# Rows of the LSTM's three hidden-state buffers 136 instead of 128 bytes apart, with two other buffers moved

## The chip, the cores and the metric

The kernel runs on one core of a Trainium2 chip. Its time is that of the device, in microseconds, as the median of several runs. The core's engines are TensorE (PE, whose weight loads are shown as PEld), VectorE (DVE), ScalarE (ACT), GpSimd (POOL) and SyncE (SP, which starts the transfers). They run beside each other and wait for each other by semaphores. On-chip memory has 128 partitions; an offset in the code, in KB, is one within each partition.

## The reference, cut to what is computed

64 sequences of 128 positions with 128 features pass two graph layers (a product with a weight matrix, one with the adjacency matrix, relu). Then four LSTMs follow, with p = 1, 2, 3, 4: each cuts the positions into windows of p, runs p steps over each window and writes the last hidden state to the window's last position. The sum with the input is normalised. A second network and a normalisation of the same form follow.

```python
h = relu(einsum('ts,bsh->bth', adj, x @ Wg0 + bg0))
h = relu(einsum('ts,bsh->bth', adj, h @ Wg1 + bg1))
for p in range(1, 5):
    nw = T // p
    wins = h[:, :nw * p, :].reshape(B * nw, p, Hd)
    last = lstm_last(Wih[p - 1], Whh[p - 1], bih[p - 1], bhh[p - 1], wins)
    h = h.at[:, arange(nw) * p + (p - 1), :].set(last.reshape(B, nw, Hd))
x = layernorm(x + h)
...
agg = einsum('nm,bmd->bnd', A_hat, x)
h = relu(batchnorm(agg @ W1.T + b1, g1, be1))
out = batchnorm(h @ W2.T + b2, g2, be2)
x = layernorm(x + out)
```

## The kernel before

Features lie on the partitions. The first stage works on 16 groups of 4 sequences (512 columns), in four rounds of four groups. It computes the two graph layers and, in their pauses, the LSTM of p = 1, which has one step per position. Every LSTM product is done in split arithmetic: the operand and the weights are each cut into a high and a low part, and `split_products` (lines 330, 331 and 334) issues three matmuls per gate: low weights on high data, high weights on high data, high weights on low data. Each has a weight load of its own. The graph layers leave their result in `g_hi` and `g_lo`.

The hidden states lie in three buffers: `hT` (the full number), `h_hi` and `h_lo` (its parts). Their shape is [128, 2, 128, 32]: two halves of 32 sequences each, 128 positions, and the 32 sequences of a half side by side. So a row is 32 numbers, 128 bytes, and positions are 128 bytes apart. VectorE writes them in the first stage group by group, 4 numbers in each of 128 rows (`one_full` line 743, `one_hi` line 748, `one_lo` line 752, with `group_at`). Groups 8 to 15 go to the second half.

The second stage runs the windows of p = 2, 3 and 4. One window step handles 16 windows (14 for p = 3) by 32 sequences, 512 (448) columns. `windows(buf, p, half, i, j)` picks position j of each window: 16 or 14 rows of 32 numbers, p rows apart. TensorE multiplies these rows of `h_hi` and `h_lo` by the input weights (3 gates by 3 products for j = 0, otherwise 4 by 3), and, from the second step of a window on, `hs_hi` and `hs_lo` by the recurrent weights (4 by 3 products). `hs_hi` and `hs_lo` are packed: 512 numbers side by side. The order of the steps is written out by hand in `SLOTS`: two chains (slots 0 and 1) take turns, each with four PSUM banks. Per step ScalarE applies sigmoid and tanh to the gates (line 529) and tanh to the cell (line 586). VectorE forms the cell (lines 803 to 810) and the hidden state (line 823), then its parts (lines 836, 838). The last step of a window of p = 2 or 3 goes back to `hT`, `h_hi` and `h_lo` as rows; all others go to `hbuf`, `hs_hi` and `hs_lo`. For p = 4 the last state is added to the input in `x_res` (line 834), and the other positions of `hT` in `add_early` (line 844). There are 8 steps for each j of p = 2, 6 for each of p = 3 and 4 for each of p = 4, 50 in all.

The third stage transposes `x_res` in TensorE (line 422), normalises, and runs the second network. It reads none of the three buffers.

All large buffers are placed by hand in one arena of 198 KB with `at(name, offset, ...)`, several in the same place one after the other. The raw LSTM weights `lw_raw` (14 KB) arrive by two transfers near the start; GpSimd cuts them into `lw_hi` and `lw_lo` (lines 315 and 317) and counts `lw_ready` up to 7. VectorE waits for `lw_ready` to be 7 ahead of its first window step, which writes where `lw_raw` lay.

Of the kernel before, what the change touches and what calls it, by code (L numbers as in the profile page):

```python
# [5 lines left out]
F32 = mybir.dt.float32  # L6
F32R = mybir.dt.float32r
# [4 lines left out]
P = 128  # L12
B = 64
T = 128
GB = 4
NT = GB * T
G = B // GB
Q = 4
ITERS = G // Q
HB = B // 2  # L20
HC = 2
EPS = 1e-5
SIG_I, SIG_F, TANH_G, SIG_O = range(4)
# [75 lines left out]
def build(nc, xT_d, xs_d, mats_d, lw_d, vecs_d, out_d):  # L99
    ctx = ExitStack()  # L100
    with ctx:
# [6 lines left out]
        def at(name, off_kb, shape, dt=F32):  # L108

            size = 4  # L110
            for n in shape[1:]:
                size *= n
            assert off_kb * KB + size <= arena_bytes, name
            return nc.alloc_sbuf_tensor_at(name, shape, dt, offset=start + off_kb * KB)

        def sb(name, shape, dt=F32):
            return ctx.enter_context(nc.sbuf_tensor(name, shape, dt))

        hT = at("hT", 0, [P, 2, T, HB])
        h_hi = at("h_hi", 32, [P, 2, T, HB], F32R)  # L120
        h_lo = at("h_lo", 64, [P, 2, T, HB], F32R)
        xt_in = at("xt_in", 96, [P, Q, NT])
        ynat = at("ynat", 104, [P, Q, NT])
        h1T = at("h1T", 112, [P, Q, NT])
        g_hi = at("g_hi", 120, [P, Q, NT], F32R)
        g_lo = at("g_lo", 190, [P, Q, NT], F32R)
        lw_hi = at("lw_hi", 128, [P, 7, 512], F32R)
        lw_lo = at("lw_lo", 142, [P, 7, 512], F32R)
        gi = at("gi", 156, [P, 2, NT])
        gf = at("gf", 160, [P, 2, NT])  # L130
        gg = at("gg", 164, [P, 2, NT])
        go = at("go", 168, [P, 2, NT])
        cell = at("cell", 172, [P, 2, NT])
        anorm = at("anorm", 172, [P, P])
        lw_raw = at("lw_raw", 176, [P, 7, 512])
        hbuf = at("hbuf", 176, [P, 2, NT])
        hs_hi = at("hs_hi", 180, [P, 2, NT], F32R)
        hs_lo = at("hs_lo", 184, [P, 2, NT], F32R)

        x_res = at("x_res", 96, [P, 2, T, HB])  # L140
        x1 = at("x1", 0, [P, B, P])
        h1 = at("h1", 32, [P, HC, G * NT])
        aggT = at("aggT", 190, [P, Q, NT])
        hr = at("hr", 128, [P, Q, HC, NT])
        outT = at("outT", 96, [P, G * NT])

        mats = sb("mats", [P, NMAT * P + 2 * HC * P])
        vecs = sb("vecs", [P, V_END])
        wg0, bg0, adjT, adj, wg1, bg1 = (mats[:, k * P:(k + 1) * P] for k in range(NMAT))
        w1T = mats[:, NMAT * P:(NMAT + HC) * P].rearrange("p (h c) -> p h c", h=HC)  # L150
        w2T = mats[:, (NMAT + HC) * P:].rearrange("p (h c) -> p h c", h=HC)
        lbias = sb("lbias", [P, 4, 4])
# [5 lines left out]
        lnsm = sb("lnsm", [P, 2, 8, Q * GB])  # L158
        st1 = sb("st1", [P, HC, G, 6])
        st2 = sb("st2", [P, G, 6])  # L160
# [4 lines left out]
        def sem(name):  # L165
            return ctx.enter_context(nc.semaphore(name))
# [5 lines left out]
        ident_step, lw_hi_ready, lw_ready = sem("ident_step"), sem("lw_hi_ready"), sem("lw_ready")  # L172
# [47 lines left out]
        def group_at(buf, n):  # L220

            return buf[:, n // 8, :, n % 8 * GB:(n % 8 + 1) * GB]
# [5 lines left out]
        def by_batch(ap):  # L228

            return ap.rearrange("p (t k) -> p t k", k=GB)  # L230

        def column(buf, b):

            return buf[:, b // HB, :, b % HB]

# [5 lines left out]
        def wb(ap, p):  # L241
            return ap[:, 0:WIN[p] * HB].rearrange("p (w b) -> p w b", b=HB)

# [279 lines left out]
        def _(act):  # L523
# [50 lines left out]
            def window_step(s, k):  # L574
                w = win[s]
                p, _, _, j = STEPS[s][k]
                n = WIN[p] * HB
                if k == 0:
                    act.wait_ge(one.h_full, G)
                elif j == 0:  # L580
                    act.wait_ge(w.h_full, k)
                for c, g in enumerate(gates_of(j)):
                    act.wait_ge(w.gate_done, gates_before(s, k) + c + 1)
                    gate(gbuf[g][:, s, 0:n], bank[4 * s + c][:, 0:n], p, g, w.gate_read)
                act.wait_ge(w.cell_ready, k + 1)
                nc.scalar.activation(gg[:, s, 0:n], cell[:, s, 0:n], ACT.Tanh).then_inc(w.tanh_ready, 1)  # L586
# [95 lines left out]
        def _(dve):  # L682
# [56 lines left out]
                                ALU.mult).then_inc(one.cell_ready, 1)  # L739

            def one_full(n):
                dve.wait_ge(one.tanh_ready, n + 1)
                V.tensor_tensor(group_at(hT, n), by_batch(go[:, n % 2, :]), by_batch(gg[:, n % 2, :]),  # L743
                                ALU.mult).then_inc(one.h_full, 1)
# [17 lines left out]
            def in_turn(n, others):  # L762

                for step in (one_cell, one_full, one_hi, one_lo):
                    step(n)
                    if others:
                        others.pop(0)()
                for other in others:
                    other()
# [103 lines left out]

            first_ln = Steps(dve, ln_step)

            dve.wait_ge(lw_ready, 7)
            left = None
            for s, k in turns():
                if (s, k) == (1, NSTEP - 1):
# [138 lines left out]
```

## Time and profile before

| | us |
|---|---|
| median of 3 runs | 446.9 (446.24 to 447.14) |
| the profiled execution's own time | 446.37 |
| its span, first to last instruction | 444.4 |
| TensorE busy (matmuls) | 414.0, 93% |
| VectorE busy | 335.1, 75% |
| ScalarE busy | 302.3, 68% |
| GpSimd busy | 13.6, 3% |

Busy times overlap, and matmuls follow each other faster than one lasts: in a row of the timeline the second column is how long one took, and the distance of two starts is what it costs TensorE. A group of instructions has the mean duration of one. The mean granted clock of TensorE is 0.987 of 2.4 GHz.

### The profile page before, as it was taken

The page shows a single profiled execution, that of the slowest core. Times are in us where ns is not written, and L with a number is a line of the kernel's source. Part 1 is how long each engine was busy: PE and PEld are TensorE (multiplying, and loading weights), DVE is VectorE, ACT ScalarE, POOL GpSimd, SP SyncE. Part 2 cuts the span into 40 slices and gives each one's busy share as a digit, 9 for nine tenths or more (in the row PEclk, how much of TensorE's full clock was granted, in tenths as well). Part 3 has the DMA queues.
Part 4 walks back from the last instruction along what each step waited for, and adds up shares of the span by engine and source line. Part 5 has one row for each costly group of instructions (what it writes and reads, how often), then busy time and mean ns, then how long its engine had stood idle before and what let it go on. Part 6 is the DMA issues. An engine that isn't in the chain of part 4 may idle for free.

```text
span 444.4 us, 5702 instructions
## 1 busy us (share of the span) xinstructions
PE 414.0 (93%) x2082; PEld 329.6 (74%) x2082; DVE 335.1 (75%) x725; ACT 302.3 (68%) x530; POOL 13.6 (3%) x20
## 2 busy tenths in 40 slices
PE   8999999997999999999999999999289998998891
PEld 8998999976787789989888887888266653443671
DVE  5687777767778778686876878887757877687986
ACT  1566666687767777676766656764568995991995
POOL 2810000000000000000000000000000000000000
PEclk9999999999999999999999999999799999999997
DMA  8230200018000000000000000000000000000135
GB/s 317 100 96 1 96 2 0 1 25 354 0 0 2 1 0 1 0 1 0 1 1 0 2 0 1 0 1 1 0 0 2 1 1 0 0 0 0 70 121 189
DMA packets 5642, 15.44 MB, mean 35 GB/s; under 512 B 752, under 2 KB 752, under 8 KB 5232
## 3 DMA queue, kind: packets, MB, share of 16 engines
q1 hardware_dynamic: 5472, 14.83, 8.9%
q8 instruction: 16, 0.26, 0.2%
q10 hardware_dynamic: 144, 0.26, 0.2%
q14 instruction: 10, 0.08, 0.1%
HBM read 10.90 MB, written 4.19 MB: 34 GB/s over the span
## 4 chain that ended last, share of the span: by engine, by line
PE 74%; DVE 12%; ACT 11%; issue 1%; DMA 1%; ACTq 0%; DVEq 0%
PE bank L330 16%; PE bank L331 16%; PE bank L334 16%; PE bank L338 10%; PE bank L502 6%; PE bank L456 6%; PE bank L441 3%; ACT x L674 2%; DVE lnst L852 2%; PE bank L422 2%; DVE cell L738 1%; DVE hT L743 1%; ACT gi L529 1%; ACT gg L544 1%; ACT outT L659 1%
## 5 line engine op out<-in xcount | busy, mean ns | idle before, releaser
L330 PE MATMUL bank<-h_hi,lw_lo 128*128 128x512 f32 (+1 forms) x182 | 71.3, 392 | 3.2 <-ACT go L529 3.0
L331 PE MATMUL bank<-h_hi,lw_hi 128*128 128x512 f32 (+1 forms) x182 | 70.6, 388 | 0.0
L334 PE MATMUL bank<-h_lo,lw_hi 128*128 128x512 f32 (+1 forms) x182 | 70.6, 388 | 0.0
L586 ACT ACTIVATE gg<-cell 128x512 f32<-128x512 f32 (+1 forms) x50 | 30.6, 613 | 47.7 <-DVE cell L810 35.5
L529 ACT ACTIVATE gi<-bank,lbias 128x512 f32<-128x512 f32 (+1 forms) x66 | 44.1, 668 | 7.9 <-PE bank L334 6.3
L331 PE MATMUL bank<-hs_hi,lw_hi 128*128 128x512 f32 (+1 forms) x128 | 48.9, 382 | 0.0
L330 PE MATMUL bank<-hs_hi,lw_lo 128*128 128x512 f32 (+1 forms) x128 | 48.9, 382 | 0.0
L334 PE MATMUL bank<-hs_lo,lw_hi 128*128 128x512 f32 (+1 forms) x128 | 48.7, 380 | 0.0
L529 ACT ACTIVATE go<-bank,lbias 128x512 f32<-128x512 f32 (+1 forms) x66 | 44.6, 676 | 0.0
L529 ACT ACTIVATE gg<-bank,lbias 128x512 f32<-128x512 f32 (+1 forms) x66 | 44.3, 671 | 0.0
L330 PEld LDWEIGHTS bank<-h_hi,lw_lo 128*128 128x128 f32 x182 | 34.2, 188 | 12.1 <-ACT go L529 3.2
L334 PEld LDWEIGHTS bank<-h_lo,lw_hi 128*128 128x128 f32 x182 | 34.2, 188 | 6.8
L331 PEld LDWEIGHTS bank<-h_hi,lw_hi 128*128 128x128 f32 x182 | 34.2, 188 | 6.2
L823 DVE TENSOR_TENSOR hbuf<-go,gg 128x512 f32<-128x512 f32 (+1 forms) x36 | 24.1, 668 | 19.6 <-ACT gg L586 19.6
L529 ACT ACTIVATE gf<-bank,lbias 128x512 f32<-128x512 f32 (+1 forms) x32 | 21.3, 665 | 20.9 <-PE bank L334 20.9
L852 DVE BATCH_NORM_STATS2 lnst<-bank 128x6 f32<-128x128 f32 x128 | 27.1, 281 | 8.3 <-PE bank L422 6.2
L338 PE MATMUL bank<-mats,ynat 128*128 128x128 f32 x256 | 30.5, 275 | 0.0
L338 PEld LDWEIGHTS bank<-mats,ynat 128*128 128x128 f32 x256 | 30.1, 192 | 0.6
L502 PE MATMUL bank<-hr,mats 128*128 128x512 f32 x64 | 27.7, 594 | 1.8 <-ACT hr L649 1.8
L456 PE MATMUL bank<-aggT,mats 128*128 128x512 f32 x64 | 29.1, 596 | 0.3 <-ACT aggT L593 0.3
L806 DVE TENSOR_TENSOR cell<-gf,cell 128x512 f32<-128x512 f32 (+1 forms) x32 | 21.1, 661 | 8.3 <-ACT gf L529 8.3
L330 PEld LDWEIGHTS bank<-hs_hi,lw_lo 128*128 128x128 f32 x128 | 24.0, 188 | 4.4
(108 smaller groups left out, 754.1 us busy)
## 6 DMA issues: line engine op xcount, KB each, us to landing
x_res<-xs_dram SPq DMA_DIRECT2D x2, 2048.0 KB, 9.4
out_dram<-x SPq DMA_DIRECT2D x16, 256.0 KB, 2.0
xt_in<-xT_dram SPq DMA_DIRECT2D x15, 256.0 KB, 3.6
lw_raw<-lw_dram SPq DMA_DIRECT2D x1, 1536.0 KB, 8.6
mats<-mats_dram SPq DMA_DIRECT2D x1, 384.0 KB, 5.0
xt_in<-xT_dram ACTq DMA_DIRECT2D x1, 256.0 KB, 3.9
mats<-mats_dram SPq DMA_DIRECT2D x1, 256.0 KB, 3.7
lw_raw<-lw_dram SPq DMA_DIRECT2D x1, 256.0 KB, 5.4
```

What stands on the lines that cost most here:

```text
L330: nc.tensor.matmul(out, lw_lo[:, wk, cols], hi, start=start, stop=False)
L331: nc.tensor.matmul(out, lw_hi[:, wk, cols], hi, start=False, stop=False)
L334: return nc.tensor.matmul(out, lw_hi[:, wk, cols], lo, start=False, stop=stop)
L338: last = nc.tensor.matmul(bank[q][:, k * P:(k + 1) * P], data[:, q, k * P:(k + 1) * P], moving, start=True, stop=True)
L441: last = nc.tensor.matmul(bank[4 + q][:, k * P:(k + 1) * P], x1[:, (r * Q + q) * GB + k, :], ahatT[:, :], start=True, stop=True)
L456: nc.tensor.matmul(bank[(4 if q in (0, 3) else 6) + h][:, :], w1T[:, h, :], aggT[:, q, :], start=True, stop=True).then_inc(w1_done, 1)
L502: last = nc.tensor.matmul(bank[q][:, :], w2T[:, h, :], hr[:, q, h, :], start=h == 0, stop=h == HC - 1)
L529: nc.scalar.activation(out, src, ACT.Tanh if g == TANH_G else ACT.Sigmoid, bias=lbias[:, p - 1, g:g + 1]).then_inc(done, 1)
L586: nc.scalar.activation(gg[:, s, 0:n], cell[:, s, 0:n], ACT.Tanh).then_inc(w.tanh_ready, 1)
L806: V.tensor_tensor(c, f, c, ALU.mult).then_inc(w.term, 1)
L823: V.tensor_tensor(h_places(s, k)[0], wb(go[:, s, :], p), wb(gg[:, s, :], p), ALU.mult).then_inc(w.h_full, 1)
L852: st.then(V.bn_stats(lnst[:, half, q * GB + k, :], src[:, k * P:(k + 1) * P]))
```

## The change

A row of `hT`, `h_hi` and `h_lo` gets 34 places instead of 32, of which the first 32 are used. So positions are 136 bytes apart, and each buffer takes 34 KB. The buffers behind them in the arena move up by 6 KB. There is no room for `lw_raw` (14 KB) and `g_lo` (8 KB) at their old homes: `lw_raw` goes to 17 KB, inside the second half of `hT`, and `g_lo` to 182 KB, where `hbuf` and `hs_hi` lie later. VectorE's wait for `lw_ready` moves from the first window step to the first write into the second half of `hT`, that of group 8.

```diff
+PITCH = HB + 2
...
-        hT = at("hT", 0, [P, 2, T, HB])
-        h_hi = at("h_hi", 32, [P, 2, T, HB], F32R)
-        h_lo = at("h_lo", 64, [P, 2, T, HB], F32R)
-        xt_in = at("xt_in", 96, [P, Q, NT])
...
-        g_lo = at("g_lo", 190, [P, Q, NT], F32R)
...
-        lw_raw = at("lw_raw", 176, [P, 7, 512])
-        hbuf = at("hbuf", 176, [P, 2, NT])
-        hs_hi = at("hs_hi", 180, [P, 2, NT], F32R)
-        hs_lo = at("hs_lo", 184, [P, 2, NT], F32R)
-
-        x_res = at("x_res", 96, [P, 2, T, HB])
+        hT, h_hi, h_lo = (at(name, off_kb, [P, 2, T, PITCH], dt)[:, :, :, 0:HB]
+                          for name, off_kb, dt in (("hT", 0, F32), ("h_hi", 34, F32R), ("h_lo", 68, F32R)))
+        xt_in = at("xt_in", 102, [P, Q, NT])
...
+        g_lo = at("g_lo", 182, [P, Q, NT], F32R)
...
+        lw_raw = at("lw_raw", 17, [P, 7, 512])
+        hbuf = at("hbuf", 182, [P, 2, NT])
+        hs_hi = at("hs_hi", 186, [P, 2, NT], F32R)
+        hs_lo = at("hs_lo", 190, [P, 2, NT], F32R)
+
+        x_res = at("x_res", 102, [P, 2, T, HB])
...
             def one_full(n):
+                if n == G // 2:
+                    dve.wait_ge(lw_ready, 7)
                 dve.wait_ge(one.tanh_ready, n + 1)
...
-            dve.wait_ge(lw_ready, 7)
             left = None
```

No instruction is added, removed or moved on any engine. Only the wait changes its place on VectorE. Before, it stands at the first instruction of the window stage; the names in brackets are the semaphores for which an instruction waits (`s0_` and `s1_` are those of the two chains, `p1_` those of the LSTM of p = 1):

```order
L748 CAST h_hi<-hT 128x128x4 [waits p1_h_full]
L752 TENSOR_TENSOR h_lo<-hT,h_hi 128x128x4 [waits p1_h_hi]
L803 TENSOR_TENSOR cell<-gi,gg 128x512 [waits s0_gate_read,lw_ready]
L823 TENSOR_TENSOR hbuf<-go,gg 128x512 [waits s0_tanh,s0_gate_read]
L836 CAST hs_hi<-hbuf 128x512 [waits s0_h_full]
```

Now it stands in the third round of the first stage, at the write of group 8:

```order
L738 TENSOR_TENSOR cell<-gi,gg 128x512 [waits p1_gate_read]
L760 SCALAR_TENSOR_TENSOR g_lo<-bank,g_hi 128x512 [waits g_hi_ready]
L745 TENSOR_TENSOR hT<-go,gg 128x128x4 [waits p1_tanh,lw_ready]
L750 CAST h_hi<-hT 128x128x4 [waits p1_h_full]
L754 TENSOR_TENSOR h_lo<-hT,h_hi 128x128x4 [waits p1_h_hi]
```

The instructions around it are the same ones in the same order.

## Rows read from the trace of the kernel before

**Rows 1.** The page's chain that ended last: shares by engine, then by line.

```profile
PE 74%; DVE 12%; ACT 11%; issue 1%; DMA 1%; ACTq 0%; DVEq 0%
PE bank L330 16%; PE bank L331 16%; PE bank L334 16%; PE bank L338 10%; PE bank L502 6%; PE bank L456 6%; PE bank L441 3%; ACT x L674 2%; DVE lnst L852 2%; PE bank L422 2%; DVE cell L738 1%; DVE hT L743 1%; ACT gi L529 1%; ACT gg L544 1%; ACT outT L659 1%
```

**Rows 2.** Three stretches: length; busy us of PE, PEld, DVE, ACT, POOL; PEclk, DMA.

```profile
0.00:97.50 97.50, 95.30 (x671) 88.24 (x672) 68.97 (x122) 57.62 (x94) 13.65 (x20) 1.00 0.20 70
97.50:311.00 213.50, 210.31 (x946) 175.63 (x946) 164.99 (x281) 143.81 (x234) 0.00 (x0) 1.00 0.05 20
311.00:444.40 133.40, 108.41 (x468) 65.76 (x466) 101.13 (x325) 100.87 (x203) 0.00 (x0) 0.96 0.09 32
```

**Rows 3.** Groups by shape on TensorE: busy us, mean ns of one, idle before.

```profile
L330 PE MATMUL bank<-h_hi,lw_lo 128*128 128x512 f32 x116 | 46.8, 403 | 3.0 <-ACT go L529 3.0
L331 PE MATMUL bank<-h_hi,lw_hi 128*128 128x512 f32 x116 | 46.5, 401 | 0.0
L334 PE MATMUL bank<-h_lo,lw_hi 128*128 128x512 f32 x116 | 46.5, 401 | 0.0
...
L331 PE MATMUL bank<-hs_hi,lw_hi 128*128 128x512 f32 x80 | 31.4, 392 | 0.0
...
L334 PE MATMUL bank<-hs_lo,lw_hi 128*128 128x512 f32 x80 | 31.1, 389 | 0.0
...
L331 PE MATMUL bank<-h_hi,lw_hi 128*128 128x448 f32 x66 | 24.1, 365 | 0.0
...
L331 PE MATMUL bank<-hs_hi,lw_hi 128*128 128x448 f32 x48 | 17.6, 366 | 0.0
```

**Rows 4.** Timeline of TensorE, p=2, j=1: start us, duration us, instruction.

```profile
156.91 0.40 PE L330 MATMUL bank<-h_hi,lw_lo 128*128 128x512 f32 x1
...
159.78 0.39 PE L330 MATMUL bank<-hs_hi,lw_lo 128*128 128x512 f32 x1
...
162.53 0.36 PE L330 MATMUL bank<-h_hi,lw_lo 128*128 128x448 f32 x1
```

**Rows 5.** The same, p=2, j=0, two steps of nine products.

```profile
147.04 0.40 PE L330 MATMUL bank<-h_hi,lw_lo 128*128 128x512 f32 x1
...
151.30 0.40 PE L330 MATMUL bank<-h_hi,lw_lo 128*128 128x512 f32 x1
```

**Rows 6.** The same, p=4, j=2.

```profile
260.68 0.40 PE L330 MATMUL bank<-h_hi,lw_lo 128*128 128x512 f32 x1
...
263.52 0.40 PE L330 MATMUL bank<-hs_hi,lw_lo 128*128 128x512 f32 x1
```

**Rows 7.** The same, p=3, j=1.

```profile
171.49 0.36 PE L330 MATMUL bank<-h_hi,lw_lo 128*128 128x448 f32 x1
...
173.93 0.37 PE L330 MATMUL bank<-hs_hi,lw_lo 128*128 128x448 f32 x1
...
176.37 0.36 PE L330 MATMUL bank<-h_hi,lw_lo 128*128 128x448 f32 x1
```

**Rows 8.** Groups by shape on VectorE.

```profile
L823 DVE TENSOR_TENSOR hbuf<-go,gg 128x512 f32<-128x512 f32 x24 | 16.6, 691 | 12.8 <-ACT gg L586 12.8
...
L738 DVE TENSOR_TENSOR cell<-gi,gg 128x512 f32<-128x512 f32 x16 | 11.7, 734 | 15.7 <-ACT go L529 15.7
...
L743 DVE TENSOR_TENSOR hT<-go,gg 128x512 f32<-128x512 f32 x16 | 11.0, 690 | 4.9 <-ACT gg L544 4.2
...
L836 DVE CAST hs_hi<-hbuf 128x512 fp32r<-128x512 f32 x20 | 8.5, 427 | 0.7
...
L748 DVE CAST h_hi<-hT 128x512 fp32r<-128x512 f32 x16 | 6.8, 423 | 0.3
```

**Rows 9.** Waits in the window stage: us in total, times, longest.

```profile
PE bank L330 <- ACT go L529: 3.0, 3, 1.6
```

**Rows 10.** Timeline of GpSimd, its last instruction.

```profile
22.90 1.29 POOL L317 TENSOR_TENSOR lw_lo<-lw_raw,lw_hi 128x512 fp32r<-128x512 f32 x1
```

**Rows 11.** Line 743 by itself: duration min/median/max, first and last start.

```profile
L743 DVE TENSOR_TENSOR hT<-go,gg x16: 681/692/693, 25.4 to 102.1; 128x512 f32<-128x512 f32 x16
```

## What was predicted, before the changed kernel ran

> **What bounds the kernel now.** I read the chain that ended last first: 74% of it is TensorE, and lines 330, 331 and 334, the three products of the LSTM's split arithmetic, are 48% of the span [rows 1]. Then the stretches: 0 to 97.5 us is the graph layers with the LSTM of length 1, 97.5 to 311 us the windows of length 2, 3 and 4, the rest the two normalisations with the second layer. In the windows TensorE is busy 210.3 of 213.5 us at a granted clock of 1.00, which is 2.4 GHz, while VectorE has 165.0 and ScalarE 143.8 [rows 2]. The waits of that stretch say the same: TensorE's matmuls waited for another engine 3.0 us there, in 3 places [rows 9]. So a nanosecond saved or added per matmul of the windows is a nanosecond of the end, 546 times for those that read h_hi and h_lo (182 for each of the three products).
>
> The change touches what these 546 matmuls read and what VectorE writes and reads in hT, h_hi and h_lo. So the question is whether the distance of rows shows in their durations. It does, and in one place only. The groups by shape give 403, 401 and 401 ns for the 512-column products that read h, against 392, 392 and 389 for those that read the packed hs buffers (line 330's row, not shown, reads as line 331's). With 448 columns (p=3) both are 365 or 366 [rows 3]. Durations overlap, so I take start to start from the timeline. For p=2, j=1, the 12 products on h start at 156.91 and the next at 159.78: 2.87/12 = 239 ns each; the 12 on hs that follow take 162.53 - 159.78 = 2.75 us, 229 ns each [rows 4]. For p=2, j=0, 18 products take 151.30 - 147.04 = 4.26 us, 237 ns each [rows 5]. For p=4, j=2, 12 on h take 2.84 us, 237 ns each [rows 6]. For p=3, j=1, 2.44 us for 12 on h and 2.44 for 12 on hs: 203 ns both [rows 7].
>
> Between the rows of one window position lie p*128 bytes: 256 for p=2, 512 for p=4, 384 for p=3. The dearer ones are those in which every row of 32 numbers begins at the same place modulo 256 bytes; where rows alternate between the two halves of 256 (p=3), as packed data does, there is no surplus. That is an inference from durations. No row shows the memory itself.
>
> **The surplus, added up.** Matmuls on h: p=2, j=0: 8 steps of 9; p=2, j=1: 8 of 12; p=4, j=0: 4 of 9; p=4, j=1, 2, 3: 4 of 12 each. Together 72 + 96 + 36 + 144 = 348 of 512 columns. p=3 has 198 of 448. Per step the surplus against packed data is 2.87 - 2.75 = 0.12 us for odd j of p=2 and 4 (8 + 8 = 16 steps: 1.9 us), 4.26/2 - 9*0.229 = 0.07 for j=0 (12 steps: 0.8), 2.84 - 2.75 = 0.09 for p=4, j=2 (4 steps: 0.4). Sum **3.1 us**. I carry the two rows of [rows 4] to p=4, odd j, since its matmuls stand in the same groups of [rows 3]; by those groups the sum is 116*(11+9+12) ns = 3.7 us, in which the first products of some groups stand too long because they waited. So 3.1 to 3.7 us is all that the present surplus holds.
>
> **What the change gives of it.** With 136 bytes the distances are 272, 408 and 544. Modulo 256 the 16 rows of p=2 begin at 0, 16, 32 ... 240, each once, and those of p=4 at 0, 32, 64 ... 224, twice each. Over a whole matmul the two halves are read equally, as with packed data, which speaks for all of the 3.1 us. But neighbouring rows now differ by 16 or 32 bytes only, so for some rows in a row most of the data still lies in one half, which speaks for a part. The ends are 3.1 (or 3.7) us and nothing; I take two thirds, **-2.0 us**, because the even spread is complete in every matmul, and the nearest row of a mixed walk (p=3) shows no surplus at all. For p=3 itself 408 makes a walk that neither stays nor alternates strictly: I enter 0, with a bound of the same surplus, 198*10 ns = +2.0 us.
>
> **VectorE's side.** 16 groups of three operations (lines 743, 748, 752) write and read h in pieces of 4 numbers, one piece per row; 14 steps write h as rows of 32. Pieces of 4 at 128 bytes cost 690 and 423 ns, the packed hbuf and hs_hi 691 and 427 [rows 8]: the distance costs nothing, so its change can bring nothing, and pieces that begin 8 bytes past a multiple of 16 are not in the trace. The nearest dearer row of the same kind is line 738's 734 ns, 43 more than 691; 90 operations by 43 ns are 3.9 us of VectorE's time. They lie beside TensorE: in the first stage VectorE has 69 of 97.5 us against TensorE's 95.3, in the windows 165 of 213.5 [rows 2]. I enter 0; without that cover it would be +3.9. Line 844 keeps its 8 additions of 768 numbers, with one more dimension in the pattern of hT: 0, and hidden too.
>
> **The homes and the wait.** lw_raw now lies in hT's second half, so the wait for the last split weights moves from the first window step to the first write of hT's second half (the group 8). GpSimd's last split began at 22.90 and took 1.29 us, so it ended at 24.2 [rows 10]; the first hT write of all, group 0's, starts at 25.4 [rows 11]. The wait is met more than 1.2 us before it could be reached; behind it on VectorE stands line 748, and nobody waits. Cost 0. g_lo at 182 KB shares its home with hbuf and hs_hi, whose first write comes in the window stage, after the last product on g_lo: 0.
>
> **Sum.** Profiled execution 446.37 us (span 444.4 and 2.0 around it) - 2.0 = 444.4. The median of the runs shown is 446.9, 0.5 above the profiled one; the forecast for a median is 446.9 - 2.0 = **444.9 us**. A few tenths of a microsecond less for the later stages is not entered; only TensorE's granted clock after the pause that follows the windows (0.96 in the mean from 311 us on [rows 2]) could move, by as little.
>
> **A rule weighed.** In 348 matmuls the trace shows a cost of the row distance of about 10 ns each [rows 3, 4]. The Trainium skill, "SBUF — State Buffer", in its note on cachelines under "Door 1: The DMA port swizzle", says that full speed needs at least two accesses to each line of 16 bytes. By it, 128 and 136 bytes cost the same, as rows of 32 numbers give two or more accesses to each line either way, and so do VectorE's pieces of 4: the time would stay 446.9, which is rival 1's. This trace does not bear it out as the only rule, since rows at 256 and 512 bytes satisfy it as well and are dearer than rows at 384.
>
> **Rivals.**
> 1. *Nothing changes* (446.9, with -0.9 to +0.9). The surplus comes from runs of rows within the same half while the next weights are read (each product has its own load of packed weights, and the loads are busy 175.6 of the 213.5 us [rows 2]), and the drift of 16 or 32 bytes leaves those runs long. For it: the surplus differs by j, 239 against 237 ns, so some meeting of two streams is involved and not distance alone. Against it: in every matmul half of the rows do move over. It is also what comes out if p=2 and p=4 gain as much as p=3 loses.
> 2. *All of it goes* (446.9 - 3.1 = 443.8, by the groups' sum 443.2). For it: p=3 has no trace of a surplus with its mixed walk. Against it: the slow drift.
> 3. *Slower*: unaligned rows. Rows now begin at multiples of 8 bytes and no longer of 128; a row of 32 numbers lies over two halves, or touches one more group of 16 bytes. The place is the 198 products of p=3, which are free of a surplus now, at the only price that the rows know, 10 ns: +2.0 us, with nothing won in p=2 and 4: 448.9. It decides from the point at which the gain on 348 matmuls falls under the loss on 198, that is, when p=2 and p=4 win less than 0.57 of what each p=3 product loses. If each of the 546 paid 10 ns more, it would be +5.5, 452.4; nothing in the rows leans to that.
> 4. *The change is hidden*: TensorE finishes earlier but waits for the gates. Against it: ScalarE and VectorE have a third and a quarter of the stage free; 0.12 us less in a step of some 5.6 us (from 151.30 to 156.91 for 24 products and no idle) cannot make them late everywhere. It would leave 446.9 and goes with rival 1.
>
> **Chances.** Some of the surplus goes, 1 to 2.9 us: 0.28. All of it: 0.22. Nothing to be measured, rivals 1 and 4: 0.22. Slower, rival 3: 0.28, of it 0.09 beyond +2.1 us. A measurement of this kernel tells 0.2%, 0.9 us, from no change. So faster 0.50, same 0.22, slower 0.28. The range: 0.05 below 443.0 (more than the present surplus), 0.10 above 449.0. The forecast's own range is 443.0 to 446.0.
>
> **What would show it.** Right: the groups of 512 columns on h fall from 401 towards 390 ns and a step's 12 products from 2.87 to 2.79 us or less, p=3 stays at 365 and 2.44 us, the window stage is about 2 us shorter and TensorE stays without idle there; VectorE's lines for h keep 690 and 423 ns. Wrong: 401 stands (rival 1), or 448-column groups rise above 366 (rival 3), or idle time of TensorE appears in the stage (rival 4), or lines 743 to 752 take longer and TensorE waits for them.

## The result, and the profile after

The changed kernel takes 452.9 us, the kernel before 446.57 us beside it: a ratio of 1.0148 with a 95% interval of 1.012 to 1.0177. It is 6.3 us slower, where 2.0 us less had been forecast. The profiled execution took 452.21 us, with a span of 450.3.

By stretches (the same columns as [rows 2], with the two last cut at 317 us instead of 311), all of it is in the windows:

```profile
0.00:97.50 97.50, 95.29 (x673) 88.08 (x674) 68.83 (x122) 57.65 (x94) 13.65 (x20) 1.00 0.19 70
97.50:317.00 219.50, 216.36 (x944) 176.64 (x943) 165.32 (x280) 144.95 (x234) 0.00 (x0) 1.00 0.05 20
317.00:450.30 133.30, 108.46 (x469) 65.76 (x467) 101.19 (x325) 101.08 (x203) 0.00 (x0) 0.96 0.09 32
```

The first stage has 95.29 us of TensorE where it had 95.30, the last one is 133.3 us long where it was 133.4. The window stage is 219.5 us instead of 213.5, and TensorE is busy in it for 6.05 us more. So nothing waits longer; products take longer. The groups by shape (columns as in [rows 3]) say which:

```profile
L330 PE MATMUL bank<-h_hi,lw_lo 128*128 128x512 f32 x116 | 48.5, 418 | 3.1 <-ACT go L529 3.1
L334 PE MATMUL bank<-h_lo,lw_hi 128*128 128x512 f32 x116 | 47.9, 413 | 0.0
L331 PE MATMUL bank<-h_hi,lw_hi 128*128 128x512 f32 x116 | 47.9, 413 | 0.0
...
L331 PE MATMUL bank<-hs_hi,lw_hi 128*128 128x512 f32 x80 | 31.2, 390 | 0.0
...
L331 PE MATMUL bank<-h_hi,lw_hi 128*128 128x448 f32 x66 | 25.3, 383 | 0.0
...
L331 PE MATMUL bank<-hs_hi,lw_hi 128*128 128x448 f32 x48 | 17.6, 367 | 0.0
```

Products on h rose from 401 to 413 ns (512 columns) and from 365 to 383 ns (448 columns); products on the packed hs stayed at 390 and 367. The timeline of TensorE takes the first group apart. The starts of p=2, j=1, which answer to [rows 4]:

```profile
158.63 0.43 PE L330 MATMUL bank<-h_hi,lw_lo 128*128 128x512 f32 x1
...
161.83 0.40 PE L330 MATMUL bank<-hs_hi,lw_lo 128*128 128x512 f32 x1
...
164.57 0.38 PE L330 MATMUL bank<-h_hi,lw_lo 128*128 128x448 f32 x1
```

12 products on h take 3.20 us, 267 ns each, where it was 2.87 us. The two steps of p=2, j=0, which answer to [rows 5]:

```profile
148.47 0.40 PE L330 MATMUL bank<-h_hi,lw_lo 128*128 128x512 f32 x1
...
152.61 0.51 PE L330 MATMUL bank<-h_hi,lw_lo 128*128 128x512 f32 x1
```

18 products take 4.14 us, 230 ns each, where it was 4.26 us. For p=4, j=1 and then j=2, the latter to be held against [rows 6]:

```profile
254.15 0.42 PE L330 MATMUL bank<-h_hi,lw_lo 128*128 128x512 f32 x1
...
257.27 0.40 PE L330 MATMUL bank<-hs_hi,lw_lo 128*128 128x512 f32 x1
```

```profile
265.89 0.39 PE L330 MATMUL bank<-h_hi,lw_lo 128*128 128x512 f32 x1
...
268.69 0.39 PE L330 MATMUL bank<-hs_hi,lw_lo 128*128 128x512 f32 x1
```

Odd j of p=4 costs 3.12/12 = 260 ns, j=2 2.80/12 = 233 ns (237 before). And for p=3, j=1, against [rows 7]:

```profile
173.66 0.38 PE L330 MATMUL bank<-h_hi,lw_lo 128*128 128x448 f32 x1
...
176.30 0.37 PE L330 MATMUL bank<-hs_hi,lw_lo 128*128 128x448 f32 x1
...
178.77 0.38 PE L330 MATMUL bank<-h_hi,lw_lo 128*128 128x448 f32 x1
```

220 ns on h, where it was 203, and 206 on hs. So the step dearer in each case is one in which rows begin 8 bytes past a multiple of 16. With 136 bytes from row to row, position t begins at 136t. For p=2, j=1 and for p=4, j=1 and 3 all 16 rows begin so, for j=0 and 2 none does, and for p=3 every second row, 7 of 14.

The sum by steps: p=2, j=1 8 * 0.33 us, p=4, j=1 and 3 8 * 0.25, p=3, j=1 and 2 12 steps of 0.19 to 0.20, p=3, j=0 6 * 9 * 16.5 ns = 0.9; against it p=2, j=0 8 * 0.06 and p=4, j=2 4 * 0.05. That is 2.6 + 2.0 + 2.3 + 0.9 - 0.5 - 0.2 = 7.1 us. Three of the six steps of p=3, j=0 ended in a pause before and took 2.12, 1.96 and 1.96 us instead of 9 * 203 ns = 1.83; now they take 1.98, 1.97 and 1.97 without one, so the pauses take up 0.6 of it and 6.5 remain. From the start of the first product of the windows to that of the last it is 213.6 us before (97.80 to 311.38) and 220.2 after (97.39 to 317.56): 6.6.

VectorE, which writes the same rows in pieces of 4 numbers, shows nothing of all this:

```profile
L825 DVE TENSOR_TENSOR hbuf<-go,gg 128x512 f32<-128x512 f32 x24 | 16.6, 691 | 12.8 <-ACT gg L586 12.8
...
L745 DVE TENSOR_TENSOR hT<-go,gg 128x512 f32<-128x512 f32 x16 | 11.1, 692 | 4.9 <-ACT gg L544 4.2
...
L750 DVE CAST h_hi<-hT 128x512 fp32r<-128x512 f32 x16 | 6.8, 425 | 0.3
```

Its group operations take 692 and 425 ns, 690 and 423 in [rows 8].

### The profile page after: what moved, and what is told of

Read it like the earlier page. It is cut to its first block, busy times and chain, and to the rows that moved or that the text cites. A ratio compares the mean times of both kernels' runs of the same rounds, so it can differ in the third digit from the quotient of the medians.

```text
span 450.3 us, 5702 instructions
## 1 busy us (share of the span) xinstructions
PE 420.1 (93%) x2082; PEld 330.5 (73%) x2082; DVE 335.3 (74%) x725; ACT 303.7 (67%) x530; POOL 13.6 (3%) x20
## 4 chain that ended last, share of the span: by engine, by line
PE 75%; DVE 12%; ACT 10%; issue 1%; DMA 1%; ACTq 0%; DVEq 0%
PE bank L330 17%; PE bank L331 16%; PE bank L334 16%; PE bank L338 10%; PE bank L502 6%; PE bank L456 5%; PE bank L441 3%; ACT x L674 2%; DVE lnst L854 2%; PE bank L422 2%; DVE cell L738 1%; DVE hT L745 1%; ACT gg L544 1%; ACT outT L659 1%; ACT x L609 1%
## 5 line engine op out<-in xcount | busy, mean ns | idle before, releaser
L330 PE MATMUL bank<-h_hi,lw_lo 128*128 128x512 f32 (+1 forms) x182 | 73.8, 405 | 3.1 <-ACT go L529 3.1
L334 PE MATMUL bank<-h_lo,lw_hi 128*128 128x512 f32 (+1 forms) x182 | 73.2, 402 | 0.0
L331 PE MATMUL bank<-h_hi,lw_hi 128*128 128x512 f32 (+1 forms) x182 | 73.2, 402 | 0.0
L810 DVE TENSOR_TENSOR gi<-gi,gg 128x512 f32<-128x512 f32 (+1 forms) x32 | 21.3, 665 | 9.9 <-ACT gg L529 9.7
```

Source lines behind the costliest of these rows:

```text
L330: nc.tensor.matmul(out, lw_lo[:, wk, cols], hi, start=start, stop=False)
L331: nc.tensor.matmul(out, lw_hi[:, wk, cols], hi, start=False, stop=False)
L334: return nc.tensor.matmul(out, lw_hi[:, wk, cols], lo, start=False, stop=stop)
L810: V.tensor_tensor(i, i, g, ALU.mult).then_inc(w.term, 1)
```

## The experiments

All start from the changed kernel. e1, e4, e8, e11 and e12 were timed over 10 or 12 executions. The others (e2, e3, e5, e6, e7, e9 and e10) were executed once each. Executions of the kernel before spread from 444.9 to 448.4 us beside them, so a single time says nothing about a difference of 1 or 2 us; what those runs show is read from their traces. Theory A, from the profile after: TensorE pays for each row of moving data that begins off a multiple of 16 bytes. Its rivals: B, rows that lie across two stretches of 128 bytes; C, the new homes or the moved wait; D, 136 bytes as a distance.

**e1: homes and wait alone.**

```diff
-        hT, h_hi, h_lo = (at(name, off_kb, [P, 2, T, PITCH], dt)[:, :, :, 0:HB]
-                          for name, off_kb, dt in (("hT", 0, F32), ("h_hi", 34, F32R), ("h_lo", 68, F32R)))
+        hT = at("hT", 0, [P, 2, T, HB])
+        h_hi = at("h_hi", 34, [P, 2, T, HB], F32R)
+        h_lo = at("h_lo", 68, [P, 2, T, HB], F32R)
```

> All three buffers keep rows 128 bytes apart, but every buffer lies in its new home and the wait for the split weights is at its new place. Theory A (the 16 bytes: a product on h is dear for each row that begins 8 bytes past a multiple of 16): no difference from before, 446.6 within 0.9; groups of h at 401 ns (512 columns) and 365 ns (448). Theory B (a row that lies across two stretches of 128 bytes is dear): the same. Theory C (the homes or the wait cost the 6 us): 452 to 453.

Measured: 446.28 us against 446.31, ratio 1.0001 (0.9985 to 1.0016). The groups are those of before:

```profile
L332 PE MATMUL bank<-h_hi,lw_hi 128*128 128x512 f32 x116 | 46.5, 401 | 0.0
...
L332 PE MATMUL bank<-h_hi,lw_hi 128*128 128x448 f32 x66 | 24.2, 366 | 0.0
```

Theory C falls: the homes and the wait cost nothing, as predicted. All of the loss belongs to the 136 bytes.

**e2 and e3: 128 bytes again, but h_hi and h_lo begin 8 or 16 bytes later.**

```diff
-        h_hi = at("h_hi", 34, [P, 2, T, HB], F32R)
-        h_lo = at("h_lo", 68, [P, 2, T, HB], F32R)
+        h_hi = at("h_hi", 34, [P, 2 + 2 * T * HB], F32R)[:, 2:].rearrange("p (a t b) -> p a t b", a=2, t=T)
+        h_lo = at("h_lo", 68, [P, 2 + 2 * T * HB], F32R)[:, 2:].rearrange("p (a t b) -> p a t b", a=2, t=T)
```

(e3: 4 in place of 2. The lines are e1's before and the experiment's after.)

> Homes as in e1, rows 128 bytes apart, but h_hi and h_lo begin 8 bytes later, so that every row of theirs begins 8 bytes past a multiple of 16 and lies across two stretches of 128 bytes. Theory A: the 348 products of 512 columns cost about 267 ns start to start instead of 240 (+27 to +30), the 198 of 448 columns about 203 + 33 = 236; in all +10 and +6.5 us, 462 to 463. Theory B: the same here; e3 tells them apart. Theory D (the distance of 136 bytes itself, not where rows begin): 446.6, 401 and 365 ns.

> As e2, but h_hi and h_lo begin 16 bytes later. Every row begins at a multiple of 16 and still lies across two stretches of 128 bytes. Theory A: as e1, 446.6 within 1; the surplus of p=2 and 4 (237 to 240 ns) stays, since all rows still begin at one place modulo 256. Theory B: nearly as dear as e2, 460 or more.

Measured: e2 459.83 us, e3 447.30 us, beside 446.31. The starts of p=2, j=1 and of p=3, j=1 in e2:

```profile
159.87 0.42 PE L333 MATMUL bank<-h_hi,lw_lo 128*128 128x512 f32 x1
...
162.98 0.41 PE L333 MATMUL bank<-hs_hi,lw_lo 128*128 128x512 f32 x1
```

```profile
175.28 0.40 PE L333 MATMUL bank<-h_hi,lw_lo 128*128 128x448 f32 x1
...
178.11 0.37 PE L333 MATMUL bank<-hs_hi,lw_lo 128*128 128x448 f32 x1
...
180.59 0.40 PE L333 MATMUL bank<-h_hi,lw_lo 128*128 128x448 f32 x1
```

and of p=2, j=1 in e3:

```profile
156.23 0.39 PE L333 MATMUL bank<-h_hi,lw_lo 128*128 128x512 f32 x1
...
159.04 0.40 PE L333 MATMUL bank<-hs_hi,lw_lo 128*128 128x512 f32 x1
...
161.80 0.37 PE L333 MATMUL bank<-h_hi,lw_lo 128*128 128x448 f32 x1
```

In e2 a product on h takes 3.11/12 = 259 ns with 512 columns and 2.83/12 = 236 ns with 448. In e3 it takes 234 ns, 5 less than before, where theory A as written had expected the old surplus to stay. (e11 below is e3's kernel timed over 12 executions: 445.40 us.) In both every row crosses a border of 128 bytes, so theory B falls, and theory D with it: the distance is 128 here and the penalty is there. What e2 has and e3 has not is the start at 8 past a multiple of 16. The 8 bytes between the two are also a change of place, but shifts of 16, 32, 64 and 128 bytes (e3, e12, e8, e6) move a product on h by 5 ns at most. The time of e2 fell short of the forecast by 2 to 3 us, since the 512-column products stayed at 260 and not 267 ns. Why such rows cost 267 ns for p=2 at 136 bytes, and 260 for p=4 there and for both at 128, no run shows.

**e5: 136 bytes, the used part of a row 8 bytes later.**

```diff
-        hT, h_hi, h_lo = (at(name, off_kb, [P, 2, T, PITCH], dt)[:, :, :, 0:HB]
+        hT, h_hi, h_lo = (at(name, off_kb, [P, 2, T, PITCH], dt)[:, :, :, PITCH - HB if name != "hT" else 0:PITCH if name != "hT" else HB]
```

> The changed kernel with its 136 bytes, but the used 32 numbers of a row of h_hi and h_lo are the last of the 34 places and not the first, so each row begins 8 bytes later. Theory A (rows that begin 8 past a multiple of 16): even and odd positions change roles. p=2, j=0 and p=4, j=0 and 2 become dear (about 260 ns start to start), p=2, j=1 and p=4, j=1 and 3 fall to 230 to 235; p=3 stays at about 219 with its other seven rows dear. Theory D (136 bytes as a distance): the groups stay as in the changed kernel, j=1 dear.

Measured: 451.06 us, beside 446.73. First the two steps of p=2, j=0, then p=2, j=1:

```profile
147.08 0.43 PE L330 MATMUL bank<-h_hi,lw_lo 128*128 128x512 f32 x1
...
151.88 0.40 PE L330 MATMUL bank<-h_hi,lw_lo 128*128 128x512 f32 x1
```

```profile
157.44 0.40 PE L330 MATMUL bank<-h_hi,lw_lo 128*128 128x512 f32 x1
...
160.23 0.40 PE L330 MATMUL bank<-hs_hi,lw_lo 128*128 128x512 f32 x1
...
163.00 0.38 PE L330 MATMUL bank<-h_hi,lw_lo 128*128 128x448 f32 x1
```

The roles changed: 4.80/18 = 267 ns for j=0 (230 in the changed kernel) and 2.79/12 = 233 ns for j=1 (267). The distance is 136 in both. The steps of p=4 follow: j=0 and 2 take 260 ns and j=1 and 3 take 228 to 230 (apart from single products that started late), and p=3 stays at about 219. Theory A holds for every group that it names; only its 260 ns for p=2, j=0 was 267.

**e9 and e10: is it paid per row or per line, and by 4 bytes too?** e9 is e1 with hs_hi and hs_lo, whose data are one run per product, beginning 8 bytes later (hs_lo lies another 1 KB higher, to fit); e10 is e2 with 4 bytes.

```diff
-        hs_hi = at("hs_hi", 186, [P, 2, NT], F32R)
-        hs_lo = at("hs_lo", 190, [P, 2, NT], F32R)
+        hs_hi = at("hs_hi", 186, [P, 2 + 2 * NT], F32R)[:, 2:].rearrange("p (s n) -> p s n", s=2)
+        hs_lo = at("hs_lo", 191, [P, 2 + 2 * NT], F32R)[:, 2:].rearrange("p (s n) -> p s n", s=2)
```

> Homes as in e1; only the packed buffers hs_hi and hs_lo begin 8 bytes later, so that the 512 or 448 numbers of one product are one run that begins 8 bytes past a multiple of 16. Theory G (the cost is paid once where a run of data begins, for each of 16 rows in e2): products on hs cost about 2 ns more, 229 to 231 and 203 to 206 ns, 0.8 us in all. Theory H (it is paid for every line of 16 bytes that is read askew): products on hs cost as much as the misaligned ones on h, 255 ns or more, +10 us over 384 products.

> As e2, but h_hi and h_lo begin 4 bytes later instead of 8, rows 128 bytes apart. If any start off a multiple of 16 costs the same: 260 ns for 512 columns and 235 for 448, about 459 to 460 us. If only the half-line start does: 237 to 239 and 203 ns, 446.5. A cost that grows with the numbers that the row's last line lacks would lie between.

Measured: e9 447.43 us, e10 458.53 us, beside 446.36. The starts of p=2, j=1 in e9 (h, hs, next), then in e10:

```profile
156.66 0.40 PE L331 MATMUL bank<-h_hi,lw_lo 128*128 128x512 f32 x1
...
159.53 0.39 PE L331 MATMUL bank<-hs_hi,lw_lo 128*128 128x512 f32 x1
...
162.33 0.36 PE L331 MATMUL bank<-h_hi,lw_lo 128*128 128x448 f32 x1
```

```profile
159.56 0.42 PE L333 MATMUL bank<-h_hi,lw_lo 128*128 128x512 f32 x1
...
162.67 0.40 PE L333 MATMUL bank<-hs_hi,lw_lo 128*128 128x512 f32 x1
...
165.42 0.40 PE L333 MATMUL bank<-h_hi,lw_lo 128*128 128x448 f32 x1
```

In e9 the twelve products on hs take 2.80 us, 233 ns each, 4 more than in [rows 4], and those of p=3 do not change. So a run of 2048 bytes that lies askew from end to end costs a few ns at most, and 16 runs of 128 bytes cost 20 and more: it is paid where a row begins or ends, not on every 16 bytes. Theory H falls. Whether the 4 ns of e9 belong to the start of the run is open, since e7 below adds as much to the same products without touching their data. In e10 4 bytes cost as 8 do: 259 ns. Aligned, a row of 128 bytes touches eight stretches of 16 bytes; begun 4 or 8 bytes off, it touches nine. Whether TensorE pays for the start itself or for the ninth stretch no run separates: that would take a shorter row that begins off a multiple of 16 and ends on one.

**e6 and e7: what the old surplus is.** e6 is e1 with h_hi and h_lo 128 bytes later. e7 leaves h alone and moves lw_hi and lw_lo, with xt_in, ynat, h1T and g_hi 1 KB lower to make room:

```diff
-            return nc.alloc_sbuf_tensor_at(name, shape, dt, offset=start + off_kb * KB)
+            return nc.alloc_sbuf_tensor_at(name, shape, dt,
+                                           offset=start + off_kb * KB - (896 if name in ("lw_hi", "lw_lo") else 0))
```

> Homes as in e1, rows 128 bytes apart, h_hi and h_lo begin 128 bytes later. Theory E (the surplus at distances of 256 and 512 comes from two streams of TensorE, data and weights, meeting in one half of 256 bytes) and theory F (it comes from the place of h alone): both say that j=0 and j=2 of p=2 and 4 now take 239 to 240 ns and j=1 and 3 take 237; p=3 stays. Time as e1. If nothing changes, the place modulo 256 is not what tells 237 from 239.

> Homes as in e1, h untouched; only lw_hi and lw_lo (with the buffers ahead of them) lie so that their place modulo 256 changes by 128 bytes. Theory E (data and weights meet): even and odd j change roles as in e6, 239 to 240 ns for j=0 and 2, 237 for j=1 and 3. Theory F (the place of h alone): as e1, 237 for even j and 239 for odd ones.

Measured: e6 447.15 us, e7 447.39 us, beside 446.73. The two steps of p=2, j=0 in e6, then in e7:

```profile
145.93 0.40 PE L332 MATMUL bank<-h_hi,lw_lo 128*128 128x512 f32 x1
...
150.24 0.40 PE L332 MATMUL bank<-h_hi,lw_lo 128*128 128x512 f32 x1
```

```profile
147.49 0.40 PE L332 MATMUL bank<-h_hi,lw_lo 128*128 128x512 f32 x1
...
151.81 0.40 PE L332 MATMUL bank<-h_hi,lw_lo 128*128 128x512 f32 x1
```

and p=2, j=1 in e6, then in e7:

```profile
155.83 0.40 PE L332 MATMUL bank<-h_hi,lw_lo 128*128 128x512 f32 x1
...
158.67 0.40 PE L332 MATMUL bank<-hs_hi,lw_lo 128*128 128x512 f32 x1
```

```profile
157.44 0.40 PE L332 MATMUL bank<-h_hi,lw_lo 128*128 128x512 f32 x1
...
160.27 0.40 PE L332 MATMUL bank<-hs_hi,lw_lo 128*128 128x512 f32 x1
...
163.06 0.36 PE L332 MATMUL bank<-h_hi,lw_lo 128*128 128x448 f32 x1
```

Both give 4.31 or 4.32 us for 18, 240 ns each, where [rows 5] have 237, and for j=1 e6 has 2.84/12 = 237 ns and e7 2.83/12 = 236, where [rows 4] have 239. The other steps of p=2 and 4 do the same. Moving the weights alone swaps even and odd j, as moving the data does. So theory F falls, and the 3 ns by which even and odd j differ hang on how the place of the data stands to the place of the weights that are loaded meanwhile, as theory E says. In e7 the products on hs rose too, to 2.79/12 = 233 ns. Most of the surplus, 236 or 237 ns against 229 for packed data, stayed in e6, and in e7 it shrank only because the packed products rose. For that part theory E is not shown. How the two streams meet inside the memory, no run shows.

**e4, e8, e11 and e12: what of the old surplus can be had.** e4 has rows of h_hi and h_lo 144 bytes apart, hT at 128 (the buffers from xt_in on 2 KB higher, to fit). The others are e1 with h_hi and h_lo 64, 16 and 32 bytes later.

```diff
-PITCH = HB + 2
+PITCH = HB + 4
...
+        hT = at("hT", 0, [P, 2, T, HB])
+        h_hi = at("h_hi", 32, [P, 2, T, PITCH], F32R)[:, :, :, 0:HB]
+        h_lo = at("h_lo", 68, [P, 2, T, PITCH], F32R)[:, :, :, 0:HB]
```

> Rows of h_hi and h_lo 144 bytes apart, hT packed at 128: distances of 288, 432 and 576 bytes, every row at a multiple of 16. Theory A with the gain that the changed kernel shows in its even rows (p=2, j=0: 231 ns; p=4, j=2: 233 ns): 512-column products at 231 to 233 ns, 448-column ones at 203, so 348 * 5 to 8 ns less than before: 1.7 to 2.8 us, 443.8 to 444.9. Theory B: slower than before by 5 us or more, as nearly every row lies across two stretches. Theory D (a distance that is no multiple of 128 is dear): slower by some us.

> Homes as in e1, rows 128 bytes apart, h_hi and h_lo begin 64 bytes later, so that each row lies half in one stretch of 128 bytes and half in the next. Theory A: no penalty of alignment, since 64 is a multiple of 16. If the surplus comes from the data staying in one half of 256 while weights are read, it shrinks from 237 to 239 ns towards the 227 to 229 ns of packed data; e3's 16 bytes gave 235. 348 * 5 to 10 ns: 1.7 to 3.5 us less than before, 443 to 444.6. Otherwise 446.3.

> e3's kernel, timed. By its trace the products on h of p=2 and 4 take 235 instead of 237 to 239 ns, 84.6 instead of 85.7 us in all: 1 us less than before, ratio 0.9975. Nothing else should differ.

> As e11, with 32 bytes. If the saving of e11 grows with the share of a row that lies in the other half of 256 bytes: 233 ns per product and 1.5 to 2 us less than before. If 16 bytes are special: as e1 or e8, 236.8 ns in the trace.

| | us | beside it, before | ratio (95%) | p=2, j=1: 12 products on h |
|---|---|---|---|---|
| e4, 144 bytes | 445.99 | 446.31 | 0.9991 (0.9977 to 1.0005) | 2.75 us |
| e8, 64 later | 445.64 | 446.73 | 0.9971 (0.9955 to 0.9987) | 2.84 us |
| e11, 16 later | 445.40 | 446.36 | 0.9977 (0.9964 to 0.999) | 2.81 us |
| e12, 32 later | 446.22 | 446.36 | 1.0 (0.9987 to 1.0013) | 2.87 us |

In e4 the starts of p=2, j=1, then of p=4, j=1:

```profile
157.61 0.39 PE L331 MATMUL bank<-h_hi,lw_lo 128*128 128x512 f32 x1
...
160.36 0.39 PE L331 MATMUL bank<-hs_hi,lw_lo 128*128 128x512 f32 x1
```

```profile
250.17 0.40 PE L331 MATMUL bank<-h_hi,lw_lo 128*128 128x512 f32 x1
...
253.06 0.40 PE L331 MATMUL bank<-hs_hi,lw_lo 128*128 128x512 f32 x1
```

With 144 bytes p=2, j=1 comes down to 229 ns, the level of packed data, but p=4, j=1 stays at 2.89/12 = 241 ns. The gain expected for p=4 is missing, and the time does not tell the rest from no change. At 576 bytes the 16 rows of p=4 begin at four places modulo 256, 64 bytes apart, four times each, so an even spread over 256 bytes does not by itself remove the surplus. e11 and e8 are 1.0 and 1.1 us faster than the kernel before, more than nothing and less than hoped. The traces account for a part. In e11 a step of odd j takes 2.81 instead of 2.87 us, 1.0 us over 16 steps, but other steps take some of it back: from the start of the first product of the windows to that of the last it is 212.9 us, where it was 213.6 before, 0.7 less. In e8 16 steps by 0.03 are 0.5 us, and the same stretch is 213.0 us, 0.5 less; the rest of its 1.1 us is not accounted for. These two are the fastest versions found. e12 gained nothing, so the gain does not grow with the shift, against my guess.

## Why the prediction was wrong

- *TensorE bounds the windows, and a nanosecond per product is one of the end.* Right: the stage grew by 6.0 us, TensorE's busy time in it by 6.05.
- *The homes and the wait cost nothing.* Right (e1: 1.0001).
- *VectorE's operations keep their durations.* Right: 692 and 425 ns, though half of its pieces now begin 8 bytes past a multiple of 16. The entry of 0 rested on the cover beside TensorE; in fact there was nothing to cover.
- *Distances of 256 and 512 bytes carry a surplus of 3.1 us, and 136 bytes takes two thirds of it.* Half right. For rows that stay at multiples of 16 it did: p=2, j=0 went from 237 to 230 ns, p=4, j=2 from 237 to 233; by the steps that is 0.7 us. The reason given, an even spread of the rows over 256 bytes, is not what the runs bear out: e4's p=4 has it and takes 241 ns. e6 and e7 show what 3 ns of the surplus hang on; the cause of the rest stays open.
- **The step that failed** is the entry of 0 for where rows begin. The working let the 16 rows of p=2 begin at 0, 16, 32 ... 240 modulo 256. That is so for j=0 alone: for j=1 every row begins 136 bytes further, 8 past a multiple of 16, and so it is for j=1 and 3 of p=4. The prediction saw unaligned rows in its third rival, but put them into p=3 alone and priced them at "the only price that the rows know, 10 ns" per product. Measured: 28 ns for p=2, odd j, 21 for p=4, odd j, and 16 to 17 for p=3, with the first two not in the entry at all. The 452.4 us that it named for 10 ns on all 546 products came close by luck: the 10 ns are the price of another thing, and the real sum is made of losses of 16 to 28 ns on some products and gains of up to 7 ns on others. It was left out of the range because nothing in the rows leaned to it. Nothing in them could: in the kernel before, every row that TensorE reads in the windows begins at a multiple of 16 bytes. An operand that is absent from the trace was bounded by the dearest row at hand, which had nothing to do with it. Of its chances, 0.09 stood on more than 2.1 us slower.
- *Weighing the rule on lines.* e2 and e3 differ by 8 bytes of shift and nothing else, 259 against 234 ns, and e10's rows, which leave one number to their last 16 bytes, cost the same as e2's, which leave two. The Trainium skill, "SBUF — State Buffer", "Door 1: The DMA port swizzle", names lines of 16 bytes, and the runs agree with that unit; its condition of two accesses to each line is met by e2's rows, and by it e2 would have been 446 us. It took 459.83, so for TensorE's moving data the measurement decides against the condition as sufficient. The same note of the Trainium skill says too that each access that crosses to a new line pays a penalty; rows that touch nine lines instead of eight cost more in every run here, which fits that half of it.

## What to carry to other kernels

When padding changes the distance of rows that TensorE reads as moving data (the operand that is not the weights), keep every row's start at a multiple of 16 bytes, for every position that is read and not only for the first: here a row of 128 bytes that begins 4 or 8 bytes off cost 1.3 to 2.4 ns each time it was read, up to 16 times per product. That was measured in a stage where TensorE has next to no idle time, so it went into the kernel's time in full. Before a layout is changed, list the alignments that the trace already holds, and treat one that it does not hold as unpriced, with a range that says so. One run with a buffer shifted by a few bytes prices an alignment alone; read it in the distance of TensorE's starts, as no wait shows it.

## What the runs showed that I had not expected

- A start off by 8 bytes costs TensorE (236 against 203 ns for 14 rows, 2.3 ns a row) and not VectorE (692 against 690 ns for 128 pieces of 16 bytes). Nor does VectorE pay in e2, where it writes `h_lo` in the windows as rows of 32 numbers that all begin 8 bytes off: 693 ns, as before.
- The place of the weights matters for the products that run while the next weights load: moved by 128 bytes, they swapped 237 and 239 ns between even and odd j, and raised the packed products from 229 to 233 ns. The Trainium skill, "SBUF — State Buffer", "Who interferes with whom", gives TensorE two independent read ports, one for the moving data and one for weights; in e7 the place of the weights changes the distance of products by 3 to 4 ns all the same.
- 16 bytes of shift of h_hi and h_lo save 1.0 us, 32 bytes nothing, 64 bytes 1.1 us.
